# One order for attention and gate, stationary expert weights, and a combine that gathers instead of scattering

### What is the reference?

```python
scores = einsum('bsd,de,bte->bst', ln(x), qk, ln(x)) / 32     # causal mask, softmax over t
x = x + einsum('bst,btd,de->bse', softmax(scores), ln(x), ov)
h = ln(x)
# gate: softmax over 16 experts; the best 2 of 4 groups by their largest score; the top 4 experts in them
c = top4_weights(softmax(h @ gate_w.T))                       # tokens x 16, four entries per row
y = einsum('tei,eid,te->td', silu(h @ w1[e]) * (h @ w3[e]), w2[e], c)   # 1024 -> 512 -> 1024
z = (silu(h @ ws1) * (h @ ws3)) @ ws2                         # shared expert, 1024 -> 1024 -> 1024
x = x + y + z
```

### What does the change do?

The three blocks become one, in which every engine follows one list of steps. Four own blocks and eight key blocks are normalized first, then attention starts; the other own blocks and their products with qk are done between the first jobs. Each block's way out, second normalization, split, gate transposes and logits sit at fixed steps among the jobs, as do the key loads. Normalization statistics use bn_stats. Only w1 and w3 of the 16 experts are converted in DRAM ahead (32 pieces); w2 is gathered from its f32 image by a DMA that casts, and the shared weights are loaded with a cast. The list of tokens is computed by matmuls of one-hots, and each tile gathers its bf16 rows by it. In the expert tiles the weights are the stationary operand, 64 matmuls over 128 columns, whose result is already transposed for w2. Results are stored in list order, and after the last tile they are gathered back, four per own block, weighted and added. Half of the shared expert runs before the tiles, half after them.

```diff
-def attention_order():
-    order = []
-    for g in range(PKT):
-        order.append(("load", g))
-        if g >= 1:
...
+def job_of(m):
+    return FIRST[m // 2] + m % 2
+
+
+
+FIN = [14, 16, 23, 25, 33, 35, 45, 47, 55, 57, 64, 66, 69, 71, 73, 75]
+NSTEP = FIN[15] + 8
+
+
+LN = [("own", m, -1) for m in range(4)] + [("key", g, -1) for g in range(8)] + [("own", 4, -1), ("own", 5, -1)]
+_later = [("own", 6, 0), ("own", 7, 0), ("own", 8, 2), ("own", 9, 2), ("own", 10, 3), ("own", 11, 3),
+          ("own", 12, 6), ("own", 13, 6), ("own", 14, 7), ("own", 15, 7)]
+for _p, _steps in ((1, (4, 5, 8, 9, 10, 11, 12, 13)), (2, (17, 18, 20, 21, 23, 24, 26, 27)),
+                   (3, (31, 32, 33, 35, 36, 37, 38, 39)), (4, (43, 44, 45, 46, 47, 48, 49, 49)),
+                   (5, (53, 53, 54, 55, 55, 56, 57, 57)), (6, (54, 56, 58, 59, 60, 61, 62, 63)),
+                   (7, (62, 63, 64, 65, 65, 66, 67, 68))):
...
+LOADS = sorted(LN + [("res", m, FIN[m] + 3) for m in range(NSLOT)], key=lambda e: e[2])
...
+PREV = {2: 0, 3: 1, 4: 2, 5: 3, 7: 4}
+BUF = {0: 0, 1: 1, 2: 0, 3: 1, 4: 0, 5: 1, 6: 2, 7: 0}
+QSTEP = {3: [(1, c) for c in range(4)], 6: [(2, 0), (2, 1)], 7: [(2, 2), (2, 3)], 10: [(3, 0), (3, 1)],
+         11: [(3, 2), (3, 3)]}
+FILL0 = 74
+NG_EARLY = 2
+
+
+def turns(s):
+
+    if s == 0:
+        out = [("owntp", 4), ("owntp", 5)]
+    else:
+        out = [(what + "tp", k) for what, k, at in LN if at == s - 1]
+    out += [("ftp", m) for m in range(NSLOT) if FIN[m] + 1 == s]
+    out += [x for m in range(NSLOT) if FIN[m] + 6 == s for x in (("ghi", m), ("glo", m))]
+    out += [("glog", m) for m in range(NSLOT) if FIN[m] + 7 == s]
+    return out
+
+
...
-    w_img = nc.dram_tensor("w_img", [NEX2, 128, WCOL], F32, kind="ExternalInput").ap()
+    w13_img = nc.dram_tensor("w13_img", [(NEXP + 2) * 128, 8192], F32, kind="ExternalInput").ap()
+    w2_img = nc.dram_tensor("w2_img", [(NEXP + 2) * 128, 4096], F32, kind="ExternalInput").ap()
     tabs = nc.dram_tensor("tabs", [128, NTAB], F32, kind="ExternalInput").ap()
-    blank = nc.dram_tensor("blank", [ZROWS, XW], F32, kind="ExternalInput").ap()
-    out_d = nc.dram_tensor("out", [NSLOT + 1, 128, D], F32, kind="ExternalOutput").ap()
-    wb = nc.dram_tensor("wb", [NEX2 * 128, WCOL], BF16).ap()
-    xs_d = nc.dram_tensor("xs_d", [NROW, XW], F32).ap()
+    btabs = nc.dram_tensor("btabs", [128, BTAB], F32, kind="ExternalInput").ap()
+    out_d = nc.dram_tensor("out", [NSLOT, 128, D], F32, kind="ExternalOutput").ap()
+    wb13 = nc.dram_tensor("wb13", [NW, 8192], BF16).ap()
+    wb2 = None if W2_CAST else nc.dram_tensor("wb2", [NW, 4096], BF16).ap()
+    xr_d = nc.dram_tensor("xr_d", [NT, D], BF16).ap()
+    ys_d = nc.dram_tensor("ys_d", [NROW, D], F32).ap()
...
+        NCV = 32 if W2_CAST else 48
+        CV_STEP = [2 + (n * 64) // NCV for n in range(NCV)]
+
+        def convert(g, n):
+            e, part = n // (NCV // 16), n % (NCV // 16)
+            r = slice(e * 128, (e + 1) * 128)
+            if part < 2:
+                c = slice(part * 4096, part * 4096 + 4096)
+                g.dma_start(wb13[r, c], w13_img[r, c]).then_inc(cv_done, 16)
...
+            def weights13(i):
+                if i >= 4:
+                    w.wait_ge(h3_mm, i - 3)
+                    w.wait_ge(w13_in[wi(i)], 16 * (i // 4))
+                j = tile_of(i)
+                g.indirect_dma_start(W13[wi(i)][:, :], None, wb13,
+                                     bass.IndirectOffsetOnAxis(ap=WIX[:, j:j + 1], axis=0),
+                                     bounds_check=last, oob_is_err=False).then_inc(w13_in[wi(i)], 16)
+
...
+            def rows(i):
+                if i >= 3:
+                    w.wait_ge(x_tp, i - 2)
+                    w.wait_ge(x_in[i % 3], 16 * (i // 3))
+                j = tile_of(i)
+                g.indirect_dma_start(xin(i), None, xr_d,
+                                     bass.IndirectOffsetOnAxis(ap=TOKI[:, j:j + 1], axis=0)).then_inc(x_in[i % 3], 16)
...
+            for i in range(NTILE):
+                if i + 3 < NTILE:
+                    rows(i + 3)
+                if i + 4 < NTILE:
+                    weights13(i + 4)
+                if 1 <= i and i + 3 < NTILE:
+                    weights2(i + 3)
+            for h in range(2):
+                w.wait_ge(y_out[h], 16 * ((NTILE + 1 - h) // 2))
+            w.wait_ge(h3_mm, NTILE)
+            for n in range(TOPK * NSLOT):
+                m, k = n // TOPK, n % TOPK
+                if n >= 8:
+                    w.wait_ge(fa_add, n_after(n - 8))
+                g.indirect_dma_start(gb(n), None, ys_d,
+                                     bass.IndirectOffsetOnAxis(ap=POSI[:, k * NSLOT + m:k * NSLOT + m + 1], axis=0)
+                                     ).then_inc(gb_in[n % 8], 16)
...
-                s.dma_start(XIN[:, (i % 4) * XW:(i % 4 + 1) * XW],
-                            xs_d[j * 128:(j + 1) * 128, :]).then_inc(x_in[i % 4], 16)
-            s.wait_ge(add_done, 16 * NTILE)
...
-                    g.indirect_dma_start(xs_d, bass.IndirectOffsetOnAxis(ap=POSI[:, n:n + 1], axis=0),
-                                         XR[:, m * XW:(m + 1) * XW], None).then_inc(sc_done, 16)
...
-            def add(i):
-                w.wait_ge(y_ev0, i + 1)
-                w.wait_ge(y_ev1, i + 1)
-                w.wait_ge(add_done, 16 * i)
-                g.indirect_dma_start(out_d.rearrange("s p d -> (s p) d"),
-                                     bass.IndirectOffsetOnAxis(ap=xmeta(i, 0, 1).bitcast(I32), axis=0),
-                                     ys(i), None, compute_op=ALU.add).then_inc(add_done, 16)
...
-            for i in range(NTILE):
-                if i + 4 < NTILE:
-                    weights(i + 4)
-                add(i)
...
+            def way_out(s):
+                for m in range(NSLOT):
+                    if FIN[m] == s:
+                        w.wait_ge(ll_done, nresc(job_of(m)))
+                        w.wait_ge(ex_done, job_of(m) + 1)
+                        w.wait_ge(f_norm, m - 1)
+                        v.reciprocal(smc(C_RL + m % 2), smc(C_LL + m)).then_inc(f_rl, 1)
+                    if FIN[m] + 3 == s:
+                        l, ln = LOADI[("res", m)], 4 + m % 2
+                        w.wait_ge(stg_in[l % 3], 16 * (l // 3 + 1))
+                        w.wait_ge(f_mm, m + 1)
+                        w.wait_ge(f_norm, m + 1)
+                        v.tensor_tensor(acc(m), stg("res", m), sbuf_s(("fov", m))[:, :], ALU.add).then_inc(f_add, 1)
+                        w.wait_ge(f_add, m + 1)
+                        w.wait_ge(g_norm, m - 1)
...
+                    if FIN[m] + 5 == s:
+                        w.wait_ge(g_norm, m + 1)
+                        w.wait_ge(g_thi, m)
+                        w.wait_ge(own_tp, NSLOT)
+                        w.wait_ge(xr_out, 16 * m)
+                        v.tensor_copy(HI[lane(m)][:, :], acc(m)).then_inc(g_hi, 1)
...
+            def tokens(k):
+                if k >= 2:
+                    w.wait_ge(l_mm, k - 1)
+                la = LA[:, (k % 2) * 2048:(k % 2 + 1) * 2048]
+                lb = LB[:, (k % 2) * 2528:(k % 2 + 1) * 2528]
+                lb_p = spread(lb, (158, 16), (1, NTILE))
+                lb_m = spread(lb[:, NTILE:NTILE + 1], (158, 16), (1, NTILE))
+                v.tensor_tensor(b3(la, 128), spread(IO128, (0, 16), (1, 128)),
+                                spread(RQF[:, k * 16:k * 16 + 1], (1, 16), (0, 128)), ALU.is_equal).then_inc(l_ab, 1)
+                step(v.tensor_tensor(lb_m, spread(IO79, (0, 16), (1, NTILE)),
+                                     spread(RQF[:, 64 + k * 16:65 + k * 16], (1, 16), (0, NTILE)), ALU.is_equal))
+                v.tensor_scalar(lb_p, lb_m, tab("p"), None, ALU.mult).then_inc(l_ab, 1)
+                w.wait_ge(l_ab, 3 * k + 2)
+                v.tensor_tensor(lb_m, lb_m, spread(tab("m128"), (1, 16), (0, NTILE)), ALU.mult).then_inc(l_ab, 1)
...
-                if i >= 1:
-                    w.wait_ge(a_tp, i)
-                    w.wait_ge(y_mm, 2 * (i - 2))
-                    v.tensor_copy(two(AT, i - 1, 512), ATP[:, :]).then_inc(a_ev, 1)
...
+                    v.tensor_tensor(two(AT, i, 512), sil(i), sbuf_s(("up", i))[:, 512:1024], ALU.mult).then_inc(h_mul, 1)
                 if i >= 1:
                     w.wait_ge(y_mm, 2 * (i - 1) + 1)
-                    w.wait_ge(add_done, 16 * (i - 3))
-                    w.wait_ge(ck_done, i)
-                    v.tensor_scalar(ys(i - 1)[:, 0:512], YP[:, 0:512], CK[:, (i - 1) % 4:(i - 1) % 4 + 1],
-                                    None, ALU.mult).then_inc(y_ev0, 1)
-
-        def ffn_scalar(s):
+                    w.wait_ge(y_out[(i - 1) % 2], 16 * ((i - 1) // 2))
+                    v.tensor_copy(two(YS, i - 1, D)[:, 0:512], PB[:, 0:512]).then_inc(y_ev0, 1)
+                if i + 2 < NTILE:
+                    xev(i + 2)
...
```

(226 more changed lines are left out.)

1619 lines of the change are left out of this document (798 added, 821 removed).

### What did one profiled run look like?

How to read it: one execution, slowest core, us unless ns; L and a number is a source line. 1 busy time by engine, 2 the same in 40 slices (tenths; PEclk the granted TensorE clock), 3 DMA queues, 4 the chain that set the end, 5 groups by cost and what they waited for, 6 DMA issues and landing times. The chain is left out here.

```text
span 2374.6 us, 25212 instructions; the slowest of 8 cores (2274.1 to 2374.6 us)
## 1 busy us (share of the span) xinstructions
PE 1500.9 (63%) x8300; PEld 734.5 (31%) x8300; DVE 791.5 (33%) x1717; ACT 615.2 (26%) x983; POOL 298.4 (13%) x270
## 2 busy tenths in 40 slices
PE   1567547285554756646664599956675676866766
PEld 1223223142222323223322264423232332333332
DVE  4325223162332334334644355102232222322322
ACT  4544113041222223223434273211111111111111
POOL 0000000000000000000000001561232232322322
PEclk9988768697777878778787789978797887988988
DMA  7118975999497498461211312796666766666675
GB/s 163 53 62 142 125 110 90 126 148 120 105 113 142 109 134 152 82 123 70 63 62 45 106 79 50 235 237 200 171 102 174 187 141 175 104 149 175 104 185 89
DMA packets 62032, 296.84 MB, mean 125 GB/s; under 512 B 15408, under 2 KB 15664, under 8 KB 56752
## 3 DMA queue, kind: packets, MB, share of 16 engines
q0 software_dynamic: 32768, 185.29, 44.2%
q1 hardware_dynamic: 29136, 109.93, 17.2%
HBM read 472.01 MB, written 155.17 MB: 264 GB/s over the span
## 5 line engine op out<-in xcount | busy, mean ns | idle before, releaser
L592 PE MATMUL PS_PV<-VP,PTS 128*128 128x512 bf16 x1088 | 285.4, 421 | 18.0 <-ACT PTS L508 7.8
L581 PE MATMUL PSPT<-IDB,PBF 128*128 128x128 bf16 x544 | 50.2, 245 | 310.6 <-ACT PTS L508 310.5
L1155 PE MATMUL XTP<-IDB,XIN 128*128 128x128 bf16 x632 | 56.3, 241 | 253.2 <-DMA XIN<-xs_d 253.1
L183 DVE TENSOR_SCALAR_CACHE_REDUCE VP<-STG 128x1024 bf16<-128x1024 f32 x64 | 77.9, 1216 | 351.5 <-DMA STG<-x_seq 348.9
L1055 ACT ACTIVATE YS<-YP,CK 128x512 f32<-128x512 f32 x79 | 54.4, 688 | 536.6 <-PE YP L1189 469.2
L592 PEld LDWEIGHTS PS_PV<-VP,PTS 128*128 128x128 bf16 x1088 | 113.3, 107 | 163.0 <-issue 72.7
L199 ACT ACTIVATE SM<-SM,CONST 128x1 f32<-128x1 f32 x80 | 23.5, 294 | 532.3 <-DVE SM L194 531.6
L961 DVE COPY XT<-XTP 128x1024 bf16<-128x1024 bf16 x79 | 54.5, 690 | 295.4 <-PE XTP L1155 295.4
L1177 PE MATMUL H<-ACC,XT 128*128 128x512 bf16 x640 | 147.5, 384 | 1.7 <-DVE XT L961 1.7
L581 PEld LDWEIGHTS PSPT<-IDB,PBF 128*128 128x128 bf16 x544 | 40.5, 109 | 333.4 <-issue 324.1
L810 POOL DMA_INDIRECT out<-YS,XIN x79 | 125.2, 1584 | 136.4 <-DMA out<-YS,XIN 106.5
(11 more groups left out here) (172 smaller groups left out, 2166.0 us busy)
## 6 DMA issues: line engine op xcount, KB each, us to landing
wb<-w_img POOLq DMA_DIRECT2D x18, 3072.0 KB, 39.0
STG<-x_seq SPq DMA_DIRECT2D x64, 512.0 KB, 9.3
XIN<-xs_d SPq DMA_DIRECT2D x79, 272.0 KB, 2.8
xs_d<-blank SPq DMA_DIRECT2D x9, 2176.0 KB, 25.5
STG<-x_own SPq DMA_DIRECT2D x16, 512.0 KB, 4.0
XOWNF<-x_own SPq DMA_DIRECT2D x16, 512.0 KB, 6.7
out<-ACC SPq DMA_DIRECT2D x16, 512.0 KB, 4.7
out<-ACC POOLq DMA_DIRECT2D x16, 512.0 KB, 7.7
```

The costliest lines, as they stand in the source:

```text
L183: v.tensor_scalar(dump, src, 1.0, 0.0, ALU.mult, ALU.add, accum_out=lncell(lane, MSUM)).then_inc(steps, 1)
L581: i = t.transpose(PSPT2[:, kt * 128:(kt + 1) * 128], PBF[:, lo: lo + 128], IDB[:, :])
L592: i = t.matmul(PS_PV[:, half * 512:(half + 1) * 512], PTS[:, lo: lo + 128], vslice(p % 2, kt, half * 512, 512), start=(kt == 0), stop=(kt ...
L1155: ins = t.transpose(XTP[:, dch * 128:(dch + 1) * 128], xin(i)[:, dch * 128:(dch + 1) * 128], IDB[:, :])
```

### What were the times without the change?

| what | value |
|---|---|
| time, median of 3 runs | 2393.48 us (2384.13 to 2398.38) |
| time of the profiled execution | 2376.16 us |
| its span, slowest core (core 1) | 2374.6 us |
| spans of the 8 cores | 2274.1 to 2374.6 us |
| TensorE matmul busy | 1500.9 us (63%) |
| VectorE, ScalarE, GpSimd busy | 791.5, 615.2, 298.4 us |
| mean granted TensorE clock of core 1 | 0.832 of full |
| moved by DMA, core 1 | 296.84 MB, mean 125 GB/s |

### What did the forecast say?

The prediction took late key blocks to bound attention and the chain of indirect adds to bound the tiles. 2393 less 515 saved plus 245 added gave 2123; about 40 us for the clock made 2080 us, range 1960 to 2230.

### Faster or slower?

The kernel now needs 27.1% less time.

The kernel after takes 1728.95 us (median of 10 runs, 1713.93 to 1844.09) against 2378.56 us for the kernel before on the same chips (10 runs, 2356.44 to 2430.24). The ratio is 0.7285, with a 95% interval of 0.7246 to 0.7325. In some executions the cores of one die run slower at a lower granted clock, so the ratios compare only the others, and as the profiled execution of the kernel after was such a one (one die 1.8% longer than the other), all that follows is read from core 1, which lies on the other die and is also the core shown of the kernel before: 2374.6 us before, 1711.3 us after, 663 us apart.

The account below looks back on a forecast made before the run.

Parts of the forecast that it names:

- the right limit in attention: Attention: input bounds it, not TensorE; VectorE stands 349 us before key blocks not landed, TensorE then 311 us before its transposes.
- 120 of the 311 us: Attention: saving taken from TensorE's wait before transposes, for less conversion, no blank fills and panels that no longer drain.
- 70 us charged for the work moved in: Jobs of attention: the qk product and logits moved among them cost back perhaps 70 us.
- 40 us credited for the clock: Denser stretches: a better granted clock, as at 1400 to 1560 us, takes off about 40 us, 2123 to 2080.
- A third less conversion: Attention: key loads compete with a third less conversion, one ground for taking 120 of the 311 us.
- About 80 us: Start: TensorE nearly idle at first; attention now starts after four own and eight key blocks, saving about 80 us.
- 100 us for gate and normalization: Between attention and tiles: gate and second normalization leave the path, saving about 100 us.
- 80 us for the deferred half of the shared expert: After the last tile: half of the shared expert, about 80 us, is hidden under the combine's 229 us.
- 25 us for the token list: Building the token list adds some 25 us.
- 560 us and 215 less: Expert tiles: about 7 us a tile instead of 9.8, so 79 tiles take 560 us, 215 us less.
- the way to a slower end: Tiles: token rows queue behind 3 MB weight fetches, tiles stay near 9.8 us; about 2450 us in all, slower 0.05.
- 229 us: After the last tile: gathers, loads and stores of the output move 50 MB at 220 GB/s, taking 229 us.

### Why was the prediction right in direction and wrong in size?

**The main cause.** Attention gave 427 of the 663 us, from 1144 to 717 us between the first product with K and the last with V. Of that, 191 to 300 us came from relieving the DMA engines, depending on the kernel in which it is measured, and the rest from the new order of the work. The old kernel converted 18 weight sets of 3 MB in DRAM, f32 to bf16, and filled a 22 MB list, while VectorE took the key blocks strictly in turn, so one late block stopped everything behind it. With the conversions and fills moved behind attention and nothing else changed, the old kernel's attention took 844 us, 300 us less; that is the upper end, since it takes all that traffic away where the new kernel still converts 32 MB. From the other side, the new kernel with the old amount of conversion (54 MB in the old sets of 3 MB) needed 908 us for attention, 191 us more than with its own, and 1900.7 us in all against 1729; with only the ten fills put back it needed 756 us, 39 more, and 1750 us in all. Both put back at once were not run. What the order gives lies between the 127 us from 844 to 717 and the 236 us from 1144 to 908.

**The step that failed.** The prediction named the right limit in attention, key blocks that have not landed, but mis-sized what the change would give there: it took off 120 of the 311 us that TensorE stood idle before its transposes. With 70 us charged for the work moved in and 40 us credited for the clock it had 90 us for attention, where 427 were measured. "A third less conversion" was counted as if the wait would shrink in proportion. First, it was more than a third: the bytes converted fell from 54 to 32 MB, and the 22 MB of fills went too. A piece also became 1 MB instead of 3, for which the prediction had no term: cut into thirds in the old kernel, the same conversions made its attention 127 us shorter (1144 to 1017 us). Second, the wait does not follow the bytes in proportion: with 1 MB pieces in the new kernel VectorE waited 53.8 us for key blocks when 54 MB were converted and 6.4 us when 32 MB were; the DMA engines were busy 0.83 and 0.61 of these stretches. A block asked for ahead only has to land before its turn. Third, the 311 us were not all of TensorE's idle time in attention, which was 459 us and is 58 us now; the other waits, at the panel ends among them, shrank too. The charge of 70 us for the work moved in does not show: 751 more matmuls ran in the new stretch and TensorE was busy 659 us instead of 685, at a granted clock of 0.97 instead of 0.79. No run moved that work alone, so its own price stays open.

**The start.** About 80 us were predicted, 130 measured. The old kernel's first product with K began at 194 us and the new one's at 64. In the old kernel VectorE waited 69.5 us in one piece for its first key block, which was issued only at 151.6 us, after the first of the three program blocks had ended; with all conversions moved behind attention the wait was the same 69.5 us. The prediction counted these 70 us with the 349 us of VectorE's waits in attention, where they do not belong.

**Between attention and tiles.** Here 100 us for gate and normalization and 80 us for the deferred half of the shared expert, less 25 us for the token list, made 155 us; 64 were measured (278 to 214 us). The instructions on VectorE that build the list lie between 888 and 908 us, no more than the 25 us thought. But TensorE waits 72.9 us there for the shared expert's result buffers, whose adds into the output take up to 27 us to land (the longest single wait is 38.6 us). The prediction had no term for them. TensorE's busy time in the stretch did fall by 92 us (215 to 123 us).

**The tiles.** Predicted were 560 us and 215 less; measured were 549 us and 192 less, as the old stretch counted from the first matmul was 741 us. The total came out, partly by luck: the prediction had 7 us a tile at the old clock, and measured are 6.1 us of TensorE's time a tile at a clock of 0.94, plus 70 us of waits for token rows, up to 15 us each. The prediction had the old tiles bound by the chain of indirect adds; those adds were 51.8% of the chain that ended last in the old tiles and are not in the new ones, where the gathers of token rows make 32.3%. That is read from the two traces; no run changed the adds alone. The gathers are issued on the same queue as the weight fetches, which is the way to a slower end that the prediction named, but no run shows that the fetches are what delays them.

**The end.** 229 us were predicted for the combine, from 50 MB at 220 GB/s. It moved 51 MB in 167 us at 308 GB/s. The rate was taken from a stretch with another mix of transfers in which the DMA engines were busy only 0.74 of the time; in the combine they were busy 0.94. Against the old end of 18 us it costs 149 us.

**The sum.** Relative to the prediction attention gave 337 us more, the start 50 more and the end 80 less cost, while the stretch before the tiles gave 91 less and the tiles 23 less: 353 us together, which is 2080 less 1729 within 2 us. That the end and the stretch before the tiles nearly cancel is luck.

**Long packets beside short ones.** The Trainium skill, page "DMA: Bandwidth & Descriptors", section "Queues, rings and completion order", says that each DMA engine takes turns between its queues and changes only at the end of a packet. The trace agrees as far as it can show it: with the fills issued by ScalarE instead of SyncE, the old kernel kept waits of up to 38 us, about as long as a conversion takes, with conversion packets of 4.6 us next to key packets of 0.16 us. A key block is 128 packets of 4 KB; spread evenly over 16 engines and each behind one packet of 4.6 us, they would take 8 x 4.6 = 37 us (an estimate). With the conversions cut into thirds, in packets of 1.1 us, the longest wait was 21.7 us and not the 9 us of the same estimate, so turns alone do not explain it. Fills in packets of 34 KB (2.9 us each) stood on the key blocks' own queue there; whether they made the difference was not run.

### What carries over to other kernels?

Where an engine takes loads strictly in turn, its wait for them is set by the few latest and not by the typical one: look at the longest waits, and at what large transfer was in flight then. Such a wait does not fall in proportion to the background traffic: here 41% fewer converted bytes took away 88% of it (53.8 to 6.4 us). So first ask which bytes need not be moved there (here w2, which a casting gather fetches later, and a list that need not be filled), then cut what is left into small pieces and spread them. Not all bytes weigh the same: 22 MB of plain fills made the new attention 39 us longer, and 22 MB more of casting conversions (in 1 MB pieces) 130 us. A gap filled with other matmuls can cost less than their own time: TensorE was busy for fewer microseconds with 751 matmuls more, at the higher clock. When a transfer's cost is estimated from a rate, look at how busy the DMA engines were where the rate is taken from, and take it from transfers of the same kind. And when an experiment is to say how much one cause gave, run it from both ends: here the traffic was worth 300 us in the old order and about 190 to 230 us in the new one (191 for the conversions; the 39 us of the fills are added, not run together).

### What did the runs show of the hardware?

- A copy from DRAM to DRAM that casts f32 to bf16 is dear for the DMA engines: with next to nothing else to do they were busy all the time (share 1.00) while conversions and fills together wrote 124 GB/s, where the combine's gathers, loads and stores moved 308 GB/s at a share of 0.94. A conversion reads two bytes for each that it writes, and only the written ones are in the 124.
- Conversions from DRAM to DRAM that were contiguous at both ends came as packets of 32 KB written (4.6 us each), with rows of 16 KB as with rows of 8 KB; where the rows of 8 KB were not adjacent at one end, they came as packets of 8 KB (1.0 us each).
- Stationary weights with 128 moving columns lost little against 512 columns: 3.59 us for 64 matmuls against 3.47 us for 16, at full clock.
- The old kernel's attention was granted a clock of 0.79, of 0.89 once its waits for key blocks were gone, and the new one's 0.97; TensorE was busy 60%, 78% and 92% of these stretches. That busier stretches got the higher clock is what the three traces have in common; no run changed the busy share alone.
